# Propagation rounds of a graph network: every third adjacency block kept, the rest streamed as half panels from two queues

### What does this kernel compute?

```python
# label propagation, 3 rounds
norm = _gcn_norm(edge_index, edge_weight, num_nodes)
for _ in range(NUM_LAYERS):
    msg = norm[:, None] * out[row]
    agg = jax.ops.segment_sum(msg, col, num_segments=num_nodes)
    out = jnp.clip(agg * ALPHA + res, 0.0, 1.0)
...
# graph convolution, 3 rounds
for i in range(N_LAYERS):
    msg = wn[:, None] * z[src]
    z = jax.ops.segment_sum(msg, dst, num_segments=n)
    z = jax.nn.relu(z)
    z = _batchnorm(z, gammas[i], betas[i])
```

### What does the change do?

In rounds 1 to 5 the kept blocks are now every third one (2, 5, ..., 23) and the last (24); `big` is read as eight half-panel slots (128 rows by 1600 columns, 800 KB); a group is two streamed blocks and one kept block and is computed in two halves of the columns; of each half, one streamed block is loaded by SyncE's queue and the other by ScalarE's. The last block is a group of its own. The kept blocks of the count matrix are loaded one by one during round 2, each once its slot has been used.

```diff
+STREAMED = [m for m in range(NA - 1) if m % 3 != 2]
+HELD = [m for m in range(NA) if m % 3 == 2 or m == NA - 1]
+ORDER0 = STREAMED + HELD
+GROUPS = RING // 2
+PER_ROUND = 2 * GROUPS + 1
...
+        slots = big[:, :, :].rearrange("p s (t n) -> p (s t) n", t=2)
...
+        def half_used(r, k, half):
+            at = (k - 2) if k >= 2 else (k - 2 + GROUPS)
+            return PER_ROUND * (r - 1 if k >= 2 else r - 2) + 2 * at + half + 1
+
+        def load_half(eng, r, k, half, one):
+            j = 4 * k + 2 * half + one
+            m = STREAMED[2 * k + one]
+            adj = adj_w if r < 3 else adj_c
+            eng.dma_start(slots[:, j % 8, :],
+                          adj[m * P:(m + 1) * P, half * HALF:(half + 1) * HALF]).then_inc(s_blk[j % 8], 16)
...
-            def load_round(r, adj):
-                for i in range(RING):
-                    if i >= 12:
-                        sp.wait_ge(s_mm, r * NA + (i + KEPT - 3))
-                    elif i >= 4 or not first(r):
-                        sp.wait_ge(s_mm, r * NA + (i - 3))
-                    m = i if i < RING // 2 else i + KEPT
-                    sp.dma_start(big[:, i % 4, :], adj[m * P:(m + 1) * P, :]).then_inc(s_blk[i % 4], 16)
...
-            sp.wait_ge(s_mm, 2 * NA + RING // 2 + KEPT)
-            for c in range(KEPT):
-                m = RING // 2 + c
-                sp.dma_start(kept[:, c, :], adj_c[m * P:(m + 1) * P, :]).then_inc(s_kept, 16)
...
+            for r in range(1, 6):
...
+                for k in range(GROUPS):
+                    for half in range(2):
+                        if r > 1 or k >= 2:
+                            sp.wait_ge(s_mm, half_used(r, k, half))
+                        load_half(sp, r, k, half, 0)
+                    if r == 2 and k >= 2:
+                        load_kept(k - 2)
+                if r == 2:
+                    for c in range(GROUPS - 2, KEPT):
+                        sp.wait_ge(s_mm, 2 * PER_ROUND if c == KEPT - 1 else PER_ROUND + 2 * c + 2)
+                        load_kept(c)
...
+            ahead(1)
             for r in range(1, 6):
                 act.wait_ge(s_z, r + 1)
...
+                copy_z(0)
+                copy_z(1)
+                for k in range(2, GROUPS):
+                    for half in range(2):
+                        act.wait_ge(s_mm, half_used(r, k, half))
+                        load_half(act, r, k, half, 1)
+                    if k in (3, 4, 5):
+                        copy_z(k - 1)
+                copy_z(5)
+                copy_z(6)
+                if r < 5:
+                    ahead(r + 1)
                 copy_sums(r)
...
+                def group(k, blocks):
+                    pe.wait_ge(s_zr, r * 7 + (blocks[-1] // 4 + 1))
+                    if norm:
+                        pe.wait_ge(s_kept[k], 16)
+                    for half in range(2):
+                        values = []
+                        for i in blocks[:-1]:
+                            j = 4 * k + 2 * half + len(values)
+                            pe.wait_ge(s_blk[j % 8], (r - 1) * 64 + (j // 8 + 1) * 16)
+                            values.append(slots[:, j % 8, :])
+                        values.append(kept[:, k, half * HALF:(half + 1) * HALF])
+                        for c0, w, bank, col in pieces[half]:
+                            for i, value in zip(blocks, values):
+                                g = 32 * (i % 4)
+                                mm = pe.matmul(ps[g:g + 32, bank, col:col + w], zring[:, i % 8, :], value[:, c0:c0 + w],
...
+                        if k < GROUPS or half:
+                            mm.then_inc(s_mm, 1)
...
+                for k in range(GROUPS):
+                    group(k, (3 * k, 3 * k + 1, 3 * k + 2))
+                group(GROUPS, (NA - 1,))
```

More of the change, by code:

```diff
@@ L56 @@
 W_STORED = [len(range(t, 2 * RING, WSTAGE)) for t in range(WSTAGE)]
-ORDER0 = [*range(RING // 2), *range(RING // 2 + KEPT, NA), *range(RING // 2, RING // 2 + KEPT)]
+STREAMED = [m for m in range(NA - 1) if m % 3 != 2]
[3 more added lines that the diff above has]
+PER_ROUND = 2 * GROUPS + 1
 NCOL = [(n, min(512, NP - n)) for n in range(0, NP, 512)]
@@ L256, in gnn_program @@
         s_zr = sem("zring_ready")
-        s_blk = [sem(f"adj_block{q}") for q in range(4)]
-        s_kept = sem("kept_blocks")
-        s_mm = sem("block_used")
+        s_blk = [sem(f"adj_half{q}_loaded") for q in range(8)]
+        s_kept = [sem(f"kept{q}_loaded") for q in range(KEPT)]
+        s_mm = sem("group_half_used")
+        s_full = sem("second_half_used")
         s_half = sem("first_half_used")
@@ L355, in _, with load_kept @@
             sp.wait_ge(s_sum[1], CH)
+            def load_kept(c):
+                if c == 0:
+                    for t in range(CSTAGE + 2):
+                        sp.wait_ge(s_cout[t], 16 * C_STORED[t])
+                m = HELD[c]
+                sp.dma_start(kept[:, c, :], adj_c[m * P:(m + 1) * P, :]).then_inc(s_kept[c], 16)
             pairs_of = both[0:BIG, :].rearrange("(s d) o -> s (d o)", d=NP)
@@ L361, in _ @@
                 if j >= 4:
-                    sp.wait_ge(s_mm if half else s_half, i - 1)
+                    sp.wait_ge(s_full if half else s_half, i - 1)
                     sp.wait_ge(s_wcp, j - 3)
@@ L367, in _ @@
             sp.wait_ge(s_half, NA)
-            sp.wait_ge(s_mm, NA)
+            sp.wait_ge(s_full, NA)
             sp.wait_ge(s_wcp, 2 * NA)
@@ L372, in _ @@
                 sp.wait_ge(s_wout[t], 16 * W_STORED[t])
-            def load_round(r, adj):
-                for i in range(RING):
-                    if i >= 12:
-                        sp.wait_ge(s_mm, r * NA + (i + KEPT - 3))
-                    elif i >= 4 or not first(r):
-                        sp.wait_ge(s_mm, r * NA + (i - 3))
-                    m = i if i < RING // 2 else i + KEPT
-                    sp.dma_start(big[:, i % 4, :], adj[m * P:(m + 1) * P, :]).then_inc(s_blk[i % 4], 16)
[L384 to L387, removed]
-            sp.wait_ge(s_mm, 2 * NA + RING // 2 + KEPT)
-            for c in range(KEPT):
-                m = RING // 2 + c
-                sp.dma_start(kept[:, c, :], adj_c[m * P:(m + 1) * P, :]).then_inc(s_kept, 16)
-            with sp.Fori(3, 6) as r:
-                load_round(r, adj_c)
+            for r in range(1, 6):
+                if r == 3:
+                    for t in range(CSTAGE + 2):
+                        sp.wait_ge(s_cout[t], 16 * C_STORED[t])
+                for k in range(GROUPS):
[9 more added lines that the diff above has]
+                        load_kept(c)
             sp.wait_ge(s_fin, 1)
@@ L568, in group_z @@
             def group_z(g):
-                act.activation(zring[:, 4 * (g % 2):4 * (g % 2) + 4, :], zn[:, ORDER0[4 * g]:ORDER0[4 * g] + 4, :],
-                               ACT.Copy).then_inc(s_zr, 1)
+                if 4 * g + 4 <= RING:
+                    blocks = zn[:, 0:NA - 1, :].rearrange("p (a b) f -> p a b f", b=3)[:, 2 * g:2 * g + 2, 0:2, :]
+                    to = zring[:, 4 * (g % 2):4 * (g % 2) + 4, :].rearrange("p (a b) f -> p a b f", b=2)
+                else:
+                    first_m = HELD[4 * g - RING]
+                    blocks = zn[:, first_m:first_m + 10:3, :]
+                    to = zring[:, 4 * (g % 2):4 * (g % 2) + 4, :]
+                act.activation(to, blocks, ACT.Copy).then_inc(s_zr, 1)
             act.wait_ge(s_z, 1)
@@ L604, in _ @@
                     act.wait_ge(s_half, i + 1)
-                    act.wait_ge(s_mm, i + 1)
+                    act.wait_ge(s_full, i + 1)
                     if i < 19:
@@ L612, in copy_sums @@
             def copy_sums(r):
-                act.wait_ge(s_mm, NA * (r + 1))
                 if r == 0:
                     act.wait_ge(s_half, NA)
+                    act.wait_ge(s_full, NA)
+                else:
+                    act.wait_ge(s_mm, PER_ROUND * r)
                 for n in (1, 3, 5, 6):
@@ L622, in _, with ahead, copy_z @@
             copy_sums(0)
+            def ahead(r):
+                for k in range(2):
+                    for half in range(2):
+                        if r > 1:
+                            act.wait_ge(s_mm, half_used(r, k, half))
+                        load_half(act, r, k, half, 1)
+            act.wait_ge(s_half, NA)
+            act.wait_ge(s_full, NA)
+            act.wait_ge(s_wcp, 2 * NA)
+            act.wait_ge(s_ccp, 2 * NA)
+            for t in range(WSTAGE):
+                act.wait_ge(s_wout[t], 16 * W_STORED[t])
+            ahead(1)
             for r in range(1, 6):
                 act.wait_ge(s_z, r + 1)
[L627 to L630, removed]
-                                   ACT.Copy).then_inc(s_zr, 1)
[L633 to L639, removed]
+                def copy_z(g):
+                    if g >= 2:
+                        act.wait_ge(s_mm, PER_ROUND * (r - 1) + 2 * ((4 * g - 5) // 3 + 1))
+                    n = min(4, NA - 4 * g)
```

(34 more changed lines are left out.)

### Where does the old version spend its time?

The page is one execution under the profiler, slowest core; times in us unless marked ns, Lnnn a source line. Parts: engine busy times, 40 slices in busy tenths (PEclk is TensorE's granted clock), DMA queues, the critical chain, the costliest instruction groups (busy, mean ns, idle before and its releaser), DMA issues.

```text
span 4154.5 us, 65664 instructions
## 1 busy us (share of the span) xinstructions
PE 3650.0 (88%) x15883; PEld 2396.3 (58%) x15883; DVE 2566.9 (62%) x6324; ACT 2213.9 (53%) x3662; POOL 2133.7 (51%) x1582
## 2 busy tenths in 40 slices
PE   5999999999978888889999999999999754576776
PEld 2555555555546666668888888888888411132222
DVE  6555555555547776679999999999999511101011
ACT  4776776666735555557767676767666311300000
POOL 0025555555508888888888888888888300000000
PEclk9999999999988888889999999999999988778877
DMA  8962222222212222222222222222222599978764
GB/s 296 387 237 35 34 34 34 34 35 34 35 33 39 35 34 35 35 39 49 49 49 49 49 49 49 49 49 49 49 49 49 212 426 425 412 287 343 305 252 193
DMA packets 293088, 512.62 MB, mean 123 GB/s; under 512 B 153191, under 2 KB 228584, under 8 KB 275128
## 3 DMA queue, kind: packets, MB, share of 16 engines
q1 hardware_dynamic: 132232, 323.63, 21.8%
q0 software_dynamic: 137984, 39.44, 12.1%
q10 hardware_dynamic: 22832, 149.10, 8.6%
HBM read 360.07 MB, written 151.93 MB: 123 GB/s over the span
## 4 chain that ended last, share of the span: by engine, by line
PE 36%; DVE 24%; issue 14%; DMA 13%; POOL 9%; DVEq 2%; ACTq 1%; ACT 1%; SPq 0%; POOLq 0%
PE ps L678 28%; DVE kept L1024 7%; PE ps L749 6%; POOL both L433 6%; DVE kept L1034 4%; DMA adj_c<-kept 4%; POOL kept L443 3%; DMA big<-adj_c 3%; DVE prod L925 3%; DMA both<-kept 2%; DVE kept L1020 2%; DMA big<-both 1%; PE ps L785 1%; DMA adj_c<-prod 1%; DMA big<-adj_w 1%
## 5 line engine op out<-in xcount | busy, mean ns | idle before, releaser
L678 PE MATMUL ps<-prod,big 128*128 128x238 f32 (+1 forms) x9408 | 2518.6, 426 | 92.7 <-DVE prod L925 80.4
L678 PEld LDWEIGHTS ps<-prod,big 128*128 128x128 f32 x9408 | 1804.6, 195 | 717.5 <-issue 517.9
L433 POOL DMA_INDIRECT both<-kept x784 | 1289.9, 1645 | 805.3 <-DMA both<-kept 297.5
L520 ACT ACTIVATE big<-big 128x1024 f32<-128x1024 f32 (+1 forms) x392 | 581.5, 1483 | 877.2 <-PE ps L678 825.2
L443 POOL DMA_INDIRECT kept<-feat_dram,kept x784 | 839.1, 1070 | 331.2 <-issue 167.8
L515 ACT ACTIVATE big<-iota_b,kept 128x256 f32<-128x256 f32 (+1 forms) x1568 | 830.4, 600 | 0.0
L721 PE MATMUL ps<-w2mix,kept 65*128 65x384 f32 x1568 | 564.1, 502 | 29.9 <-ACT kept L555 20.7
L1034 DVE TENSOR_REDUCE kept<-kept 128x80 f32<-128x1280 f32 x392 | 561.5, 1472 | 0.0
L925 DVE SCALAR_TENSOR_TENSOR prod<-iota_a,kept,attr 128x416 f32<-128x416 f32 x784 | 475.5, 647 | 46.3 <-DMA attr<-in_ea 27.8
L1024 DVE TENSOR_TENSOR kept<-ps,kept 128x384 f32<-128x384 f32 x784 | 395.6, 545 | 0.0
L721 PEld LDWEIGHTS ps<-w2mix,kept 65*128 65x128 f32 x1568 | 283.3, 191 | 193.3 <-issue 33.3
(11 more groups left out here) (147 smaller groups left out, 1606.8 us busy)
## 6 DMA issues: line engine op xcount, KB each, us to landing
both<-big ACTq DMA_DIRECT2D x40, 2000.0 KB, 9.1
big<-both SPq DMA_DIRECT2D x50, 1600.0 KB, 12.6
big<-adj_c SPq DMA_DIRECT2D x48, 1600.0 KB, 9.9
big<-adj_w SPq DMA_DIRECT2D x32, 1600.0 KB, 10.1
kept<-keys_dram SPq DMA_DIRECT2D x392, 128.0 KB
adj_c<-kept ACTq DMA_DIRECT2D x42, 800.0 KB, 37.6
adj_w<-kept ACTq DMA_DIRECT2D x32, 800.0 KB, 36.7
kept<-in_wT SPq DMA_DIRECT2D x196, 128.0 KB
```

The costliest lines, as they stand in the source:

```text
L433: pool.indirect_dma_start(both, bass.IndirectOffsetOnAxis(ap=sc_idx[:, 2 * d + j:2 * d + j + 1], axis=0), sc_val[:, d, j, :], None, bounds ...
L520: act.activation(onehot[:, q, :, 0:wide], dist2[:, :, 0:wide], ACT.Relu, scale=-1.0, bias=1.0).then_inc(s_oh[n], 1)
L678: mm = pe.matmul(part_sums(n, part, width), onehot[:, q, k, part * P:(part + 1) * P], prod[:, q, k, 0:HI[n] * width], start=False, stop=Fa ...
```

### What were the times without the change?

| | us |
|---|---|
| time, median of 3 runs | 4155.08 (4151.52 to 4159.06) |
| the profiled execution's own time | 4156.54 |
| its span | 4154.5 |
| round 1, features ready to last block's matmuls done | 3646.6 to 3723.4 |
| round 2 | 3737.0 to 3807.9 |
| round 3 | 3831.8 to 3927.5 |
| round 4 | 3949.9 to 4027.0 |
| round 5 | 4049.9 to 4126.4 |

### What was predicted before the run?

The prediction took DMA to limit rounds 1 to 5: rounds 1, 4 and 5 save about 15, 15 and 14 us, round 3 saves 34, round 2 costs 10, 68 us less in all, giving 4087 us, between 4068 and 4110.

### What happened to the run time?

The kernel now needs 1.6% less time.

The changed kernel took 4088.69 us (median of 4 runs, 4086.97 to 4092.37) against 4155.61 us of before in the same comparison (4151.52 to 4159.06): a ratio of 0.9841, 95% interval 0.9823 to 0.9858. Its profiled execution has a span of 4088.3 us, 66.2 us less than before.

What follows compares the result with a forecast made beforehand.

Steps and rivals of the forecast that it cites:

- Rounds 1, 4 and 5, 77 to about 62 us by a continuous stream: Rounds 1, 4 and 5: half-pair loads without a break, about 62 us instead of 77, saving about 15, 15 and 14 us.
- The time to the first released slot: Start of a round: 4.5 us to the first release, with TensorE's clock low at the start.
- Issuing, landing and transfer of the twelve blocks: Within a round: 2 us to issue and land, then 46 us to transfer 19.7 MB at 433 GB/s.
- The last half group and the single block: End of a round: 8 us for the last half group and the single kept block.
- The 2 us set aside for a falling clock: Within a round: 2 us allowed for clock dips in short waits.
- Eleven groups of TensorE's become nine: TensorE's work per round: eleven groups, about 61 us, become nine, about 50 us.
- Round 2 gets 10 us worse: Round 2: five kept blocks load ahead of its last streamed halves, 17 blocks instead of 12; about 81 us instead of 71.
- Round 3 loses its wait of 17.4 us, in exchange for round 2: Round 3: loses the 17.4 us in which nothing computed, falling from 95.6 to 62 us, for round 2's 10 us.
- Its way to be slower, many short waits that hold TensorE at 1.2 GHz: TensorE in rounds: nine groups of about 10.5 us each, a round some 100 us, kernel about 4260 us; slower given 0.04.
- The sum: Rounds 1 to 5: savings of about 15, 15, 14 and 34 us less round 2's cost of 10, 68 us less.

### Why was the prediction right, and where it was off?

**The main cause.** The kernel became 1.6% faster, 4155.61 to 4088.69 us, because in rounds 1 to 5 the DMA engines, which limit these rounds, work nearly without a break, and most of that is due to the half-panel slots. With slots of whole blocks put back the kernel took 4140.48 us, 52 us more; with the order of before put back (kept blocks in the middle of the round) but half panels kept, 4110.9 us, 22 us more. In round 4: 77.4 us before, 73.5 with the new order alone, 66.8 with half panels in the old order, 63.1 with both. Asking for loads from a second queue is no part of it: with all of them from one queue the kernel took 4088.14 us. That DMA limits is shown by loading only half the columns of each streamed panel, which makes the result wrong: the kernel fell to 4019.67 us and rounds 1, 3, 4 and 5 to the 51 to 52.5 us that TensorE needs.

**Rounds 1, 4 and 5, 77 to about 62 us by a continuous stream.** Right: 63.5, 63.1 and 62.8 us, a gain of 13.7 to 14.3 us each where 14 to 15 were forecast. The forecast was a sum of terms, which in round 4 came out so. The time to the first released slot, 4.5 us in the forecast, was 5.7. Issuing, landing and transfer of the twelve blocks, 2 + 46 us, took 50.0. The last half group and the single block, 8 us, took 7.4. The 2 us set aside for a falling clock weren't needed. So two terms were too small and two too large, and that they nearly cancel is luck. In the largest, the rate was taken from the 433 GB/s at which whole blocks came in while nothing computed. The half panels came in at 420 GB/s, which makes 46.8 us of 19.7 MB where 433 makes 45.4; the other 3.2 us are asking, landing, and engines that take a while to get going (187 GB/s from 3918.5 to 3921 us).

**Eleven groups of TensorE's become nine.** True of TensorE, 11 us less to compute, but these 11 us are no term of the gain: with half panels and eleven groups round 4 was only 3.7 us longer than with nine. There the DMA engines stood idle for 8 us behind the kept groups, and the round's two ends were 4.7 us shorter.

**Round 2 gets 10 us worse.** The prediction had round 2 pay for the early loads of the count matrix's kept blocks. The direction was right and the size of after nearly (83.7 us for 81), but before was misread: round 2 took 76.4 us, not 71, since the chain of waits leaves a round at the point where the next loads are released, not where its last matmul ends. The loss was 7.3 us.

**Round 3 loses its wait of 17.4 us, in exchange for round 2.** This is the wait at its start in which nothing computed. Round 3 fell from 95.7 to 63.9 us, 32 us for 34. That this is an exchange was said; that it is worth making was taken for granted, and no run shows it: with the kept blocks asked for after the last streamed half, round 2 fell to 62.9 us, round 3 rose to 79.0, and the kernel took 4083.84 us, no longer than the 4088.69 of the changed kernel. The same bytes pass through the same engines in either order.

**Its way to be slower, many short waits that hold TensorE at 1.2 GHz.** This was the one way in which the prediction let the kernel end slower. It did not come about: in 45.5 us of round 4 in which TensorE was idle for 9.4 us in pieces of 1.0 us, the granted clock was 1.00. But it is a real mechanism a step away: with slots of whole blocks the waits were 5.2 us, the clock of the group behind one was 0.66, and the group took 8.4 us instead of 5.5. Filling three of a round's waits with matmuls of zeros made that kernel 10 us faster, though a wait of 2.0 us left unfilled was still followed by a clock of 0.77. It was at work before the change too: in round 4 the granted clock was 0.88 before and is 0.96 now. Behind a load of 9.95 us in that round of the kernel before:

```profile
3968.80:3976.00 7.20, 7.20 (x28) 1.81 (x28) 0.00 (x0) 0.00 (x0) 0.00 (x0) 0.76 0.87 370
```

**The sum.** 68 us were forecast, 67 measured. Two errors went opposite ways: the loss in round 2 was 3 us less than forecast, the gains of the other four rounds together about 4 us less. A miss of 1 us is closer than its parts deserve.

### What carries over to other kernels?

Where a ring's consumer and the DMA engines take about as long per slot, look at the size of the slot before the number of queues: it sets how late the first load of a round is asked for, how much is left to compute after the last landing, and whether consumer and loads fall into step. Work that needs no loads belongs between the loads, a piece in each group, not in one block in which the ring stands full; in this kernel that was worth 22 us with half panels, the size of the slot 52. And a load moved to an earlier stage is only gained if the DMA engines are idle there.

### What did the runs show of the hardware?

- The rate of the DMA engines at full share differed between the kernels. It was 430 to 433 GB/s where whole blocks (rows of 12,800 bytes) came in and TensorE was idle, and 418 to 422 with half panels (rows of 6,400 bytes), from one queue as from two; with rows of 3,200 bytes it was 302 GB/s at a share of 0.97. But whole blocks also came in at 400 GB/s, at a share of 0.99 over 14 us, in the kernel with filled waits, where TensorE was computing. So that the row's length makes the first difference is not shown. One line each, of the changed kernel with one queue, and of whole-block slots with filled waits:

```profile
3914.00:3955.00 41.00, 32.05 (x272) 11.92 (x266) 0.00 (x0) 1.47 (x5) 0.00 (x0) 1.00 1.02 420
...
3952.00:3966.00 14.00, 11.96 (x102) 4.14 (x100) 0.00 (x0) 0.31 (x1) 0.00 (x0) 1.00 0.99 400
```

- TensorE's clock kept its upper level, 2.4 GHz, through nine waits of 1.0 us in a row in the changed kernel (granted clock 1.00), and it fell to 1.2 GHz in or behind idle times of 5.2 us. Behind waits of 2.0 to 2.4 us both were seen: in the kernel with filled waits it stayed at 1.00 behind one of 2.0 us and fell behind another of 2.0 us in the same round (0.77 over the next 7.4 us); in the kernel with the old order and half panels it fell behind one of 2.35 us (0.69 over 5.3 us). What decides between the two was not tried.
